# Causal attention in one pass per pair of heads, or in two phases: projections and row maxima first, then scores with the negated maximum added, and the product with V

**Profiler page.** One profiled execution on the slowest core, in us unless ns is written; L12 is line 12 of the kernel. 1 busy time (PEld: TensorE's weight loads), 2 busy tenths in 40 slices (PEclk: granted clock), 3 DMA queues, 4 the chain that ended last, 5 costly groups with the idle time before them and its releaser, 6 DMA issues.

```text
span 2583.8 us, 36009 instructions; the slowest of 8 cores (2505.2 to 2583.8 us)
## 1 busy us (share of the span) xinstructions
PE 2025.8 (78%) x12936; PEld 1091.1 (42%) x12936; DVE 872.9 (34%) x1552; ACT 830.1 (32%) x1432; POOL 454.8 (18%) x556
## 2 busy tenths in 40 slices
PE   2339778696787878778586496499999999999977
PEld 1114242242422424233242144266666666666644
DVE  2332451624426154262533473001111111211174
ACT  0002707346073371726426252122222222222212
POOL 2121001010010101001030004413333333333140
PEclk9999888798788888889798698699999999999989
DMA  5569339185390944819369421025525435522433
GB/s 75 79 88 112 41 42 121 23 94 75 49 123 13 102 70 59 109 21 113 52 78 142 177 87 46 4 91 175 179 69 156 164 110 185 179 59 41 164 114 131
DMA packets 99323, 246.33 MB, mean 95 GB/s; under 512 B 55445, under 2 KB 58225, under 8 KB 86610
## 3 DMA queue, kind: packets, MB, share of 16 engines
q0 software_dynamic: 77824, 193.96, 43.3%
q1 hardware_dynamic: 21330, 50.07, 5.4%
HBM read 442.61 MB, written 100.31 MB: 210 GB/s over the span
## 4 chain that ended last, share of the span: by engine, by line
PE 60%; DMA 14%; issue 8%; DVE 7%; ACT 6%; another core or an unknown queue 3%; POOL 1%; DVEq 0%; SPq 0%; ACTq 0%; POOLq 0%
PE ps L448 16%; PE pst L469 16%; PE ps L329 7%; PE ps L303 6%; DMA rl_scratch<-rl_sb 5%; ACT att L501 4%; DMA bca<-rl_scratch 4%; DVE rl_sb L584 3%; PE ps L285 3%; DMA xstg<-x_seq 3%; PE pst L320 2%; PE pst L358 2%; PE ps L292 2%; ACT att L506 2%
## 5 line engine op out<-in xcount | busy, mean ns | idle before, releaser
L501 ACT ACTIVATE att<-pst 128x1024 bf16<-128x1024 f32 (+3 forms) x440 | 390.2, 899 | 568.9 <-PE pst L320 395.6
L329 PE MATMUL ps<-att,va 128*65 128x512 bf16 (+3 forms) x1280 | 388.1, 404 | 124.5 <-DVE att L625 122.6
L469 PE MATMUL pst<-wbuf,hT 128*128 128x512 bf16 x1984 | 448.5, 381 | 15.7 <-DVE xo L852 15.6
L551 ACT ACTIVATE hT<-ps,b 128x256 bf16<-128x256 f32 x496 | 208.3, 473 | 728.1 <-PE ps L448 347.1
L448 PE MATMUL ps<-xg,wbuf 128*128 128x256 bf16 x2944 | 325.5, 273 | 23.5 <-DVE xg L791 23.1
L448 PEld LDWEIGHTS ps<-xg,wbuf 128*128 128x128 bf16 x2944 | 286.1, 98 | 60.7 <-issue 27.7
L469 PEld LDWEIGHTS pst<-wbuf,hT 128*128 128x128 bf16 x1984 | 191.7, 98 | 230.2 <-issue 21.4
L929 POOL DMA_INDIRECT wbuf<-ffn_w,widx x184 | 182.9, 994 | 461.4 <-PE ps L428 230.4
L791 DVE CAST xg<-ps 128x512 bf16<-128x512 f32 x92 | 63.6, 692 | 571.5 <-PE ps L428 571.5
L320 PE MATMUL pst<-qT,kT 64*128 64x512 bf16 (+3 forms) x880 | 165.7, 378 | 89.2 <-ACT att L501 77.5
L329 PEld LDWEIGHTS ps<-att,va 128*65 128x65 bf16 x1280 | 109.1, 121 | 258.4 <-issue 233.3
(11 more groups left out here) (134 smaller groups left out, 1490.8 us busy)
## 6 DMA issues: line engine op xcount, KB each, us to landing
ffn_w<-ffn_w POOLq DMA_DIRECT2D x72, 1024.0 KB, 51.5
wbuf<-ffn_w SPq DMA_DIRECT2D x16, 1024.0 KB, 6.9
y_rows<-yst SPq DMA_DIRECT2D x46, 256.0 KB
xstg<-x_seq POOLq DMA_DIRECT2D x32, 256.0 KB, 3.9
bca<-rl_scratch SPq DMA_DIRECT2D x64, 128.0 KB, 2.8
xo<-x_own POOLq DMA_DIRECT2D x16, 512.0 KB, 72.9
out<-xo SPq DMA_DIRECT2D x16, 512.0 KB, 4.5
wsl<-w_attn POOLq DMA_DIRECT2D x64, 96.0 KB, 56.8
```

What stands on the lines that cost most here:

```text
L329: i = mm(ps[h][0:65, 0:nq(gi, t)], va[:, t * 130 + h * 65:t * 130 + h * 65 + 65], att[t % 4][:, h * 512:h * 512 + nq(gi, t)], start=(t == ...
L469: x = mm(pst[a][:, dc * 512:(dc + 1) * 512], hT[:, hc * 256 + a * 128:hc * 256 + (a + 1) * 128], wbuf[:, col:col + 512], start=(hc == 0), ...
L501: e.activation(att[a4][:].rearrange("p (h n) -> p h n", h=2)[:, :, 0:n], pst[par][:].rearrange("p (h n) -> p h n", h=2)[:, :, 0:n], AF.Exp ...
L551: x = e.activation(hT[:, hc * 256:(hc + 1) * 256], ps[hp % 2][:, o * 256:(o + 1) * 256], AF.Gelu, bias=b1[:, col:col + 1])
```

**Old kernel.**

- median time: 2614.12 us
- profiled execution: 2584.88 us, span 2583.8 us on the slowest core
- TensorE (PE) busy: 2025.8 us (78%)
- VectorE (DVE) busy: 872.9 us (34%)
- ScalarE (ACT) busy: 830.1 us (32%)
- transposes of x: 19.6 to 190 us
- eight pairs of heads: 190 to about 1474 us
- last two matmul stages (shared and routed experts): from about 1550 us, to the end
- granted TensorE clock, whole span, core 2: 0.906 of full speed

**Computes.**

```python
# x: (4, 4096, 1024) f32; 16 heads of 64; 8 experts + 1 shared, hidden size 2048
q, k, v = split(x @ W_attn + b_attn)
att = softmax(where(causal, q @ k.T / 8, -inf))          # per head
x = layernorm(x + (att @ v) @ W_proj + b_proj)
p = softmax(x @ router_w + router_b); top 2 of 8 experts per token, weight p
y = gelu(x @ sw1 + sb1) @ sw2 + sb2 + sum_e w_e * (gelu(x @ rw1[e] + rb1[e]) @ rw2[e] + rb2[e])
out = layernorm(x + y)
```

**Change tried.** The host passes x transposed (`x_t`, own rows first, then the other half's) and the weights of Q and K, and of V, sorted by pair. K and Q of all pairs stay in SBUF; V of all pairs is written to DRAM with 64 columns of ones beside each head's 64 columns, and is read back pair by pair. A first phase holds all projections, with up to 7/3 row-maximum units per projection unit between them. Each row-maximum unit computes a tile of scores once more, with queries on the partitions, and VectorE takes its maximum along the keys. The rest of the units run in the second phase. There the score tile is begun by a matmul that adds the negated maxima, and the diagonal masks are added by matmuls. The product with V has 128 columns instead of 65; the row sums are inverted as exp(-ln) on ScalarE after a move between partitions by GpSimd. The bias of V goes through the output projection into `bp_row`. The casts of the expert weights are issued in the second phase, three per group of the first six pairs.

```diff
+            def max_unit(p, n, ring):
+                g, sl, place, side, ci, lo, w = units_of[p][n]
...
+                x = X[slot(("p1", p, n), (dve, ("p1", p, n)), ring)]
+                for h in range(2):
+                    i = mm(x[:, h * 512:h * 512 + w], qT[h * 64:(h + 1) * 64, s0:s0 + 128],
+                           kT[h * 64:(h + 1) * 64, p * T + lo:p * T + lo + w], start=True, stop=(ci > 0),
+                           tile_position=(64 * h, 0))
+                if ci == 0:
+                    m = 0 if side == 0 else 1 + sl % 2
+                    for h in range(2):
+                        i = mm(x[:, h * 512:h * 512 + 128], identb[:], msk[:, m * 128:(m + 1) * 128],
+                               start=False, stop=True)
...
+            def score(p, g, i, o):
+                n, q0, j = width(g, i), g * 512, 15 - i
...
+                x = X[slot(("s", p, g, i, o), (act, ("exp", p, g, i, o)), [o])]
+                for h in range(2):
+                    mm(x[:, h * 512:h * 512 + n], sel[h * 64:(h + 1) * 64],
+                       negm[p % 2][h * 64:(h + 1) * 64, q0:q0 + n], start=True, stop=False,
+                       tile_position=(64 * h, 0))
+                lo, q0 = p * T + o * TC + j * 128, p * TC + q0
+                for h in range(2):
+                    m = mm(x[:, h * 512:h * 512 + n], kT[h * 64:(h + 1) * 64, lo:lo + 128],
+                           qT[h * 64:(h + 1) * 64, q0:q0 + n], start=False, stop=not diagonal(g, i),
+                           tile_position=(64 * h, 0))
+                if diagonal(g, i):
+                    c = 0 if o == 0 else 128 + j % 2 * 128
+                    for h in range(2):
+                        m = mm(x[:, h * 512 + n - 128:h * 512 + n], msk[:, c:c + 128], identb[:],
+                               start=False, stop=True)
...
+            def attend(k, o):
...
+                for h in range(2):
+                    col = (16 * o + j) * 256 + h * 128
+                    m = mm(py[h][:, 0:n], va[p % 2][:, col:col + 128],
+                           att[k % 4][:, o * 1024 + h * 512:o * 1024 + h * 512 + n],
+                           start=(i == 0 and o == 0), stop=(i == 15 - 4 * g and o == 1))
...
+            for what, p, n in first:
+                if what == "p1":
+                    max_unit(p, n, [0, 1])
+                else:
+                    project(what, p, n)
...
+            for k, (p, g, i) in enumerate(steps):
+                some, last = units_at[k]
+                for o in range(2):
+                    score(p, g, i, o)
+                    for u in attend_at(k):
+                        attend(u, o)
+                    for x in some[o:len(some) if o else 1]:
+                        max_unit(*x[1:], [2])
...
+            for k, (p, g, i) in enumerate(steps):
+                n = width(g, i)
+                for o in range(2):
+                    e.wait_ge(pe.sem, pe.at("qk", p, g, i, o))
+                    if k >= 4 and o == 0:
+                        e.wait_ge(pe.sem, pe.at("av", *steps[k - 4]))
+                    e.activation(att[k % 4][:, o * 1024:(o + 1) * 1024].rearrange(
+                                     "p (h n) -> p h n", h=2)[:, :, 0:n],
+                                 X[o][:].rearrange("p (h n) -> p h n", h=2)[:, :, 0:n],
+                                 AF.Exp, scale=0.125).then_inc(act.sem, act.step("exp", p, g, i, o))
...
+                e.reduce_max(mx[:, o:o + 2], x[:].rearrange("p (h n) -> p h n", h=2)[:, :, 0:w],
+                             axis=AX).then_inc(dve.sem, dve.step("p1", p, n))
...
+            for k, (p, g, i) in enumerate(steps):
+                if k and i == 0:
+                    sums(*steps[k - 1][:2])
+                if p < 6 and i < 3:
+                    r = (p * NG + g) * 3 + i
+                    ld(out=wb_d[r * 128:(r + 1) * 128, :], in_=d_in["ffn_w"][r * 128:(r + 1) * 128, :]
+                       ).then_inc(d_cast.sem, d_cast.step("all"))
```

More of the change, by code:

```diff
@@ L221, in emit @@
         d_out = Count(nc, es, "dma_out", table, 16)
[L223 to L235, removed]
+        steps = [(p, g, i) for p in range(NP) for g in range(NG) for i in range(16 - 4 * g)]
@@ new lines, in max_units @@
+        def max_units(p):
+            units = []
+            for g in (range(NG) if p else reversed(range(NG))):
+                for sl in range(4):
+                    for side in range(2):
+                        for ci in range(4 - g):
+                            lo = side * TC + (4 * g + sl) * 128 + ci * 512
+                            n = min(512, (side + 1) * TC - lo)
+                            units.append((g, sl, side * (4 - g) + ci, side, ci, lo, n))
+            return units
@@ new lines, in emit, with needs @@
+        units_of = [max_units(p) for p in range(NP)]
+        last_unit = [{u[0]: n for n, u in enumerate(units_of[p])} for p in range(NP)]
+        maxima = [("p1", p, n) for p in range(NP) for n in range(len(units_of[p]))]
+        projections = project_order()
+        v_order = [(p, c) for what, p, c in projections if what == "v"]
+        last_of_pair = {p: (what, p, c) for what, p, c in projections}
+        def needs(p, n):
+            g, lo, w = units_of[p][n][0], units_of[p][n][5], units_of[p][n][6]
+            made = [("q", p, g), ("k", p, lo // 512), ("k", p, (lo + w - 1) // 512)]
+            return max(made, key=projections.index)
@@ new lines, in phase_one, with beside @@
+        def phase_one():
+            order, done, credit = [], 0, 0
+            for x, unit in enumerate(projections):
+                order.append(unit)
+                credit = min(credit + 7, 9)
+                while credit >= 3 and projections.index(needs(*maxima[done][1:])) < x:
+                    order.append(maxima[done])
+                    done += 1
+                    credit -= 3
+            return order + maxima[done:], len(maxima)
+        first, early = phase_one()
+        def beside():
+            usable = [k for k, (p, g, i) in enumerate(steps) if p < NP - 1]
+            share = [3 + width(*steps[k][1:]) // 128 for k in usable]
+            table, done, seen = [([], []) for _ in steps], early, 0
+            for k, s in zip(usable, share):
+                seen += s
+                while done - early < (len(maxima) - early) * seen // sum(share):
+                    table[k][0].append(maxima[done])
+                    done += 1
+            for k, (p, g, i) in enumerate(steps):
+                if i == 2 and (p, g) != (NP - 1, NG - 1):
+                    table[k][1].append(("nm", p, g + 1) if g < 3 else ("nm", p + 1, 0))
+                if (p, g, i) == (NP - 1, 2, 4):
+                    table[k][1].append(("bp", 0, 0))
+            return table
@@ L237, in emit, with attend_at @@
+        units_at = beside()
+        rows = [("nm", 0, 0)] + [u for _, last in units_at for u in last if u[0] == "nm"]
+        def attend_at(k):
+            if k > 1 and steps[k - 1][2] == 0:
+                return []
+            return [k - 2, k - 1] if k > 2 and steps[k - 2][2] == 0 else [k - 1] if k else []
         SH0 = [("s", i) for i in range(4)]
@@ L253, in rank3 @@
             return ap.rearrange("p (t e) -> p t e", e=n)
+        SINGLE = [4, 5, 6, 7]
+        uses, owner, slot_of = [0] * 5, [None] * 8, {}
+        v_first = {}
+        for what, p, c in projections:
+            v_first.setdefault(p, c)
         def pe_program():
@@ L262, in pe_program @@
             e.wait_ge(d_const.sem, d_const.at("all"))
[L264 to L283, removed]
-                    for c in range(8):
[L285 to L299, removed]
-                    else:
[L301 to L341, removed]
-                        if t == 2 and gi:
-                            e.wait_ge(dve.sem, dve.at("ysb", p, gi - 1, 1))
-                        if t >= 2:
-                            att_v(t - 2)
-                    att_v(Lg - 2)
-                    att_v(Lg - 1)
@@ new lines, in project @@
+            def project(what, p, c):
+                if what == "v":
+                    if c == v_first[p]:
+                        e.wait_ge(d_wv[p % 3].sem, d_wv[p % 3].at(p))
+                elif c == v_first[p] and what == "k":
+                    e.wait_ge(d_wqk[p % 3].sem, d_wqk[p % 3].at(p))
+                if p == 0 and what == "k":
+                    e.wait_ge(d_xt[c].sem, d_xt[c].at("all"))
+                x = bank[slot((what, p, c), (act, (what, p, c)), SINGLE)]
+                if what == "v":
+                    for j in range(4):
+                        for h in range(8):
+                            i = mm(x[:, j * 128:(j + 1) * 128], x_chunk(c)[:, h, j * 128:(j + 1) * 128],
+                                   wv[p % 3][:, h * 128:(h + 1) * 128], start=(h == 0), stop=(h == 7))
+                else:
+                    o = 0 if what == "q" else 128
+                    for h in range(8):
```

(135 more changed lines are left out.)

375 lines of the change are left out of this document (197 added, 178 removed).

**Forecast.** TensorE and ScalarE, both near full, were to bound the second phase. Attention: 25 + 440 + 735 = 1200 us instead of 1474; experts untouched, so 2614 - 274 gives 2340 us, range 2235 to 2450.

**Effect.** Run time went up by 7.1%.

The changed kernel takes 2788.99 us (median of 4 runs, 2785.41 to 2816.72) against 2615.39 us before: ratio 1.0705, 95% interval 1.0639 to 1.0771. It is 174 us slower, where 274 us faster was forecast.

What follows compares the result with a forecast made beforehand.

Steps and rivals of the forecast that it cites:

- they carry at most 373 of the 640 maxima: Phase one: the projections, 290 us of matmuls, have room between them for at most 373 of the 640 row maxima.
- 267 maxima: Phase two: the remaining row maxima, whose TensorE work together with the masks was put at 100 us.
- A unit was estimated at 1.06 us: Row maxima: VectorE reads 870 score columns for two heads in about 1.06 us each, 395 us in phase one.
- The start of 25 us: Before the projections: 25 us allowed for loading the first weights and x, as the transposes go.
- The first phase was put at 440 us: Projections of 290 us, with row maxima of 395 us on VectorE, handoffs and scores on TensorE: 440 us.
- The second was put at 735 us: Rest of attention: ScalarE 575 plus 60 us, TensorE 590 to 670 us, both near full, hence 735 us.
- casts crowded into the second phase: Phase two: expert-weight casts, formerly spread over all attention, may also push toward 735 us; no separate time was given.
- The rival named in the prediction: Phase two: single PSUM buffers make TensorE and ScalarE alternate, about 1050 us, kernel about 2655 us; slower overall got 0.05.
- 267 of them and the masks together 100 us: Phase two on TensorE: masks and 267 row maxima add 100 us to 490 us of matmuls, 590 us at full clock.

**Why the prediction was wrong.**

**Main cause.** The change adds 640 row-maximum units, each a tile of scores computed once more on TensorE and read by VectorE. The code's own pacing rule places 297 of them between the projections. The other 343 follow in a block, with nothing beside them, since the order of the first phase is returned as `order + maxima[done:], len(maxima)`. From 474 to 876 us VectorE is busy 349 of 402 us with row maxima, while ScalarE and the DMA engines do next to nothing. With that one line changed, so that the 343 run beside the scores, the kernel took 2481.4 us instead of 2789.0, and less than the kernel before on the same chip (2616.7 us). With all row maxima and their addition left out it took 2228.5 us, against 2589.2 us for the kernel before on that chip.

**The step that failed first: "they carry at most 373 of the 640 maxima", and "267 maxima" in the second phase.** The first half was a bound, and 297 was the number. The second half was a misreading of the code, and the description of the change ahead of the prediction repeats it as a fact: the rest does not run in the second phase. The loop there that could take leftover maxima is given none. The forecast's sum, first load plus first phase plus second phase, has no term for a block between the two, and that block takes 402 us. It alone turns the forecast gain of 274 us into a loss.

**The unit was priced right; the two phases came out near for reasons that cancel.** A unit was estimated at 1.06 us of VectorE's time and measured at 1.059. The start of 25 us was met. The first phase was put at 440 us with 373 units and took 474 - 25 = 449 us, but with only some 295; at the 0.51 us that each added there, the missing 78 would have brought it to about 490 us, an estimate. The second was put at 735 us with 267 units in it and took 802 us with none, 703 us without its stall. The sum with what was measured is 1200 + 9 (first phase) + 402 (maxima alone) + 99 (stall) - 32 (second phase without it) = 1678 us, against 1680 us in the trace. So the 9 and the 32 us are no proof of the estimates behind them.

**The casts were named and not priced.** The prediction said that casts crowded into the second phase may push toward its 735 us, and stopped there. The DMA engines move next to nothing from 474 to 918 us, and are then full until the last output-projection weight lands at about 1652 us, queued behind the casts. That is 734 us after the train of casts started, and the train starts some 40 us into the second phase, so that a phase of 735 us was out of reach by its transfers alone. TensorE waits 99 us for the weights. With all casts issued before the second phase, that phase lost 113 us, from 794 to 681 us between first and last exponential, but the first grew by 68 us, and the kernel took 2743 to 2745 us. So the casts are the second cause, and with 113 us not enough to explain a loss of 206 us in attention.

**The rival named in the prediction did not happen.** It said that one PSUM tile per half would make TensorE and ScalarE take turns, for 1050 us. In the changed kernel's second phase ScalarE is busy 584 of 662 us and TensorE 614 of 662 us. They overlap for most of it. The kernel did end above the 2655 us of that sentence, but for another reason.

**Had the code been as the prediction read it,** the time would have been near 2481 us, that of the run with the leftover maxima beside the scores, 141 us above the forecast 2340 and above its range. The direction would have been right and the second phase mis-sized: 884 us between first and last exponential, not 735. The 343 units that ride in it make it 189 us longer than the 695 us that it takes without them and without its stall (794 - 99), 0.55 us per unit; against the 681 us measured with the casts moved out it is 0.59. The prediction gave 267 of them and the masks together 100 us, the time of their matmuls alone. That the matmul which adds the negated maxima weighs there too is shown: without it the phase took 830 us instead of 884. How the rest divides between TensorE's amount of work and its waits for the one PSUM tile of the maxima stays open.

**What a row maximum costs depends on its company.** Without any maxima the projections took from 25 to 325 us; with 293 reductions started between them, to 474 us: 0.51 us per unit. Beside the scores it is 0.55 to 0.59 us. Alone it is 402 us for the 347 reductions of that stretch, 1.16 us, and of the others only TensorE works, 57% of the time. The Trainium skill ("VectorE: DVE Perf Modes", section "The perf-mode tier table") states that `tensor_reduce` has only VectorE's basic rate whatever the data type; the trace agrees as far as it goes, for f32 alone, with 1219 ns for 1024 columns and 683 ns for 512. No run tried another instruction for the maxima; what the runs show is that the read can be hidden.

**What to carry to other kernels.**

When a change splits a loop into phases, find for each engine's work in which phase it ends up, from the code that builds the order and down to its last line, before any durations are multiplied; a correct price in the wrong place made a block of 402 us here, and moving the block beside other work took 308 us off the kernel. In this kernel the row maxima, 1.06 us each on VectorE, cost about half of that when they rode beside another engine's phase, and all of it and more when they had a phase of their own. Transfers need the same look: 72 MB of casts that had fitted under 1284 us of attention became a stall when they were packed into the second phase, while the DMA engines stood idle for 400 us just before; and pulling them forward delayed the small stores of V's rows, for which other engines wait, and made the first phase 68 us longer.

**What the runs showed of the hardware that was not expected.**

- The granted TensorE clock was 0.51 over all 402 us of row maxima alone, the lower of its two levels (1.2 GHz), while TensorE was busy 57% of the time in short bursts between waits for VectorE; before, between the projections, it was 1.00. In the second phase of the kernel with the maxima moved, with TensorE busy 88%, it was 0.98. The busy share alone does not tell: with VectorE's read halved TensorE was busy 75% of that stretch and the clock still at 0.51, while it was 0.85 over the eight pairs of heads of the kernel before (190 to 1474 us, a mix of stretches), at 76%. In the changed kernel the low clock cost at most the 53 of 402 us in which VectorE was idle. The Trainium skill ("TensorE: Matmul & The Clock Gate", section "HAM oscillation — how this bites in real kernels") describes a clock that falls at each wait for a transfer and so swings; here, with waits for another engine, it stayed down.
- With the DMA engines full (share 0.94 to 1.00) the core moved 114 to 133 GB/s, casts included, and what was in flight became slow: casts took 136.8 us to land instead of 51.5. The 256 KB stores of V's rows, issued from another queue and landing in 2.0 us in the changed kernel, took 13.5 us with the casts beside them (share 0.61 to 0.89).
- Two moves that each made the kernel faster did not add up: moving all the casts alone gained some 45 us, but with the maxima and 24 of the casts moved the kernel took 2536.8 us, with the maxima alone 2481.4 us.
